# Second layer of a two-layer block: matmul operand pairs in float32r in place of float16

## The chip, the cores and the metric

The kernel runs on one core of one Trainium2 chip. The metric is the device time of an execution in microseconds. A core has TensorE (PE) for matmuls, VectorE (DVE), ScalarE (ACT), GpSimd (POOL) and SyncE (SP), which work side by side and wait for each other on semaphores. Matmuls read SBUF and accumulate in one of eight PSUM banks of 128 x 512 fp32.

## The reference

The input x is 1024 tokens of 512 values. Two layers are computed, each on the normalised input and added to x:

```python
x = L0_attn_x
xn = _layernorm(x, axis=-1)
x = x + _L0_attn_ref(xn, ...) + _L0_ffn_ref(xn, ...)
xn = _layernorm(x, axis=-1)
x = x + _L1_attn_ref(xn, L1_attn_mask, L1_attn_weight, L1_attn_bias) + _L1_ffn_ref(xn, L1_ffn_U1, ...)
return x
```

The first layer (a small model of width 64 and depth 4, and a feed-forward of ternary weights, 512 to 1792) is not touched by the change. The second layer is

```python
# _L1_attn_ref: weight 512 x 512, kept in the 32 x 32 blocks whose mask is on
out = jnp.einsum('bsk,nk->bsn', data, w) + bias
# _L1_ffn_ref: RANK 128, INTER 1376
P = jnp.einsum('bsh,hr->bsr', x, U1)
H = jnp.einsum('bsr,rf->bsf', P, V1) + b1
gate, up = (H[..., :INTER], H[..., INTER:])
act = jax.nn.silu(gate) * up
Z = jnp.einsum('bsi,ir->bsr', act, U2)
out = jnp.einsum('bsr,rh->bsh', Z, V2) + b2
```

## The kernel before

Tokens lie in two blocks b of 512, each of four tiles t of 128. `dense_order` writes out the order of the dense work: for each block 14 pairs of steps gate and up, then the down product in 16 pieces; then, for the second layer, 11 steps ("hidden", b, i), the masked product ("attn", b, t) and ("out", b, t). `build_order` puts everything else (casts, the small model, norms, transposes) between these steps at positions that tables of numbers give. Every engine walks the same list and runs its own part of each step, so each engine's order is fixed.

An exact fp32 operand is split in two float16 parts. ACT writes the high part of an activation (yh L866, ph L914, acth L818, zh L929), and DVE (yl L1007, plow L1160, zl L1175) or POOL (actl L1308) writes what is left of it. For weights DVE casts the high part (L1125), POOL the rest (L1323); these are U1, V1, U2, V2 and the masked W. `three_passes` then multiplies high by high (L596), high by low (L597) and low by high (L598). All five products of the second layer go through it: u1, gate and up of hidden (V1), `low_rank_down` (U2, three units of lag behind hidden), attn (Wh, Wl) and out (V2). All have 512 moving columns. Transposes of fp32 tiles are L590 and L676, and L754 is the one plain fp32 product.

In hidden step i PE computes both halves of unit i, ACT takes silu (L921), DVE multiplies (hid, L1169), ACT writes acth, POOL actl, and PE's U2 product of the unit waits for hid_lo, which actl raises. POOL also holds the remaining weight parts (Wl, V2l) and the bias additions (L1298).

Tiles of the second layer share SBUF with dead tiles of the first (`overlay`). V1's parts lie over the gate and up weights, so a cast of V1's piece i waits until the up product of block 1 that last reads what lies there is done.

## Time and profile before

| | us |
|---|---|
| median of 3 runs | 274.41 |
| lowest, highest | 273.94, 274.42 |
| the profiled execution | 274.41 |
| its span | 271.6 |

| engine | busy us | share of the span |
|---|---|---|
| PE, matmuls | 262.9 | 97% |
| PE, weight loads (overlap matmuls) | 136.9 | 50% |
| DVE | 188.1 | 69% |
| ACT | 129.3 | 48% |
| POOL | 148.4 | 55% |

The times of the profile begin with the span. A matmul's recorded time runs to its modelled end in the pipeline, so neighbours overlap, and the distance between two starts is what one occupies. The second layer fills the part from about 194 us to the end.

### The profile page before, as it was taken

Reading aid. Unit: us, or ns where it says so; the run is one execution under the profiler, and the core shown is the slowest. Engines: PE = TensorE matmul, PEld = TensorE weight load, DVE = VectorE, ACT = ScalarE, POOL = GpSimd, SP = SyncE. Lnnn points to the kernel's source line nnn. Section 1 sums busy time; section 2 is a strip of 40 time slices with the busy share of each in tenths; the row PEclk is TensorE's granted clock in tenths of the full one; section 3 lists DMA queues with packets and bytes.
Section 4 is the critical chain, followed back from the end, with each engine's and each line's share of the span. In section 5 each row is a group of like instructions: output and inputs, shape, how many; then the busy total and the mean of one; then the engine's idle time right before and its main releaser. Section 6 shows DMA issues by size and latency. Waiting matters only on the chain.

```text
span 271.6 us, 4677 instructions
## 1 busy us (share of the span) xinstructions
PE 262.9 (97%) x1678; PEld 136.9 (50%) x1678; DVE 188.1 (69%) x299; ACT 129.3 (48%) x222; POOL 148.4 (55%) x182
## 2 busy tenths in 40 slices
PE   7599999999999999999999999999999999999994
PEld 2395455555545555555454554564444445444441
DVE  4688878968865888686888678888568595533314
ACT  2524487736455246574767451450176412356500
POOL 5987945396731172628456563414189990066920
PEclk9999999999999999999999999999999999999999
DMA  6999997101020010300120203100200002200004
GB/s 196 275 287 244 255 207 125 40 2 31 7 80 1 2 39 0 80 0 0 40 80 17 68 1 118 39 0 2 61 18 0 0 4 77 80 0 0 0 0 154
DMA packets 12037, 17.86 MB, mean 66 GB/s; under 512 B 880, under 2 KB 6768, under 8 KB 12016
## 3 DMA queue, kind: packets, MB, share of 16 engines
q1 hardware_dynamic: 6624, 12.23, 14.0%
q0 software_dynamic: 4960, 4.98, 11.5%
q10 hardware_dynamic: 432, 0.38, 0.4%
q8 instruction: 13, 0.21, 0.3%
q14 instruction: 8, 0.07, 0.1%
HBM read 20.46 MB, written 2.10 MB: 83 GB/s over the span
## 4 chain that ended last, share of the span: by engine, by line
PE 92%; DMA 3%; DVE 1%; ACT 1%; SPq 1%; issue 0%; DVEq 0%
PE bank L745 18%; PE bank L629 18%; PE bank L628 18%; PE bank L596 9%; PE bank L598 9%; PE bank L597 9%; DMA stage<-in_gate 3%; PE bank L676 3%; PE bank L590 2%; PE bank L707 2%; PE bank L697 1%; PE bank L696 1%; PE bank L665 1%; DVE X L1181 1%; PE bank L684 1%; PE bank L718 1%
## 5 line engine op out<-in xcount | busy, mean ns | idle before, releaser
L1302 POOL TENSOR_TENSOR hidl<-hid,hidh 128x512 f16<-128x512 f32 x28 | 33.0, 1178 | 31.3 <-ACT hidh L811 31.1
L628 PE MATMUL bank<-xh,gatew 128*128 128x512 f16 (+1 forms) x136 | 43.8, 341 | 2.2 <-ACT gatew L852 2.2
L628 PE MATMUL bank<-xh,upw 128*128 128x512 f16 (+1 forms) x136 | 43.9, 341 | 0.0
L629 PE MATMUL bank<-xl,upw 128*128 128x512 f16 (+1 forms) x136 | 43.8, 341 | 0.0
L629 PE MATMUL bank<-xl,gatew 128*128 128x512 f16 (+1 forms) x136 | 43.8, 341 | 0.0
L745 PE MATMUL bank<-downw,hidh 128*128 128x512 f16 x112 | 42.5, 379 | 0.0
L745 PE MATMUL bank<-downw,hidl 128*128 128x512 f16 x112 | 42.4, 379 | 0.0
L1206 POOL TENSOR_TENSOR root<-var,powers 128x4 f32<-128x4 f32 (+1 forms) x25 | 23.8, 956 | 31.8 <-DVE var L1048 31.2
L1308 POOL TENSOR_TENSOR actl<-hid,acth 128x512 f16<-128x512 f32 (+1 forms) x22 | 25.5, 1165 | 25.8 <-ACT acth L818 25.4
L906 ACT ACTIVATE silu<-bank,early 128x512 f32<-128x512 f32 x28 | 19.3, 688 | 27.4 <-PE bank L629 26.6
L1169 DVE SCALAR_TENSOR_TENSOR hid<-bank,early,silu 128x512 f32<-128x512 f32 (+1 forms) x22 | 16.5, 750 | 18.3 <-ACT silu L921 15.6
L921 ACT ACTIVATE silu<-bank,early 128x512 f32<-128x512 f32 (+1 forms) x22 | 15.1, 688 | 21.1 <-PE bank L598 20.8
L1137 DVE SCALAR_TENSOR_TENSOR hid<-bank,early,silu 128x512 f32<-128x512 f32 x28 | 21.0, 751 | 4.1 <-PE bank L629 3.4
L628 PEld LDWEIGHTS bank<-xh,gatew 128*128 128x128 f16 x136 | 13.3, 98 | 13.7 <-issue 2.4
L811 ACT ACTIVATE hidh<-hid 128x512 f16<-128x512 f32 x28 | 17.6, 627 | 4.7 <-DVE hid L1137 4.7
L629 PEld LDWEIGHTS bank<-xl,gatew 128*128 128x128 f16 x136 | 13.3, 98 | 11.3
L628 PEld LDWEIGHTS bank<-xh,upw 128*128 128x128 f16 x136 | 13.3, 98 | 10.9
L629 PEld LDWEIGHTS bank<-xl,upw 128*128 128x128 f16 x136 | 13.3, 98 | 10.9
L745 PEld LDWEIGHTS bank<-downw,hidh 128*128 128x128 f16 x112 | 11.0, 98 | 11.8
L745 PEld LDWEIGHTS bank<-downw,hidl 128*128 128x128 f16 x112 | 11.0, 98 | 11.9
L596 PE MATMUL bank<-ph,V1h 128*128 128x512 f16 (+1 forms) x44 | 16.7, 379 | 0.2 <-DVE plow L1160 0.2
L896 ACT ACTIVATE yffh<-bank,early 128x512 f16<-128x512 f32 x16 | 11.0, 688 | 12.2 <-PE bank L697 12.2
(183 smaller groups left out, 563.0 us busy)
## 6 DMA issues: line engine op xcount, KB each, us to landing
X<-in_x SPq DMA_DIRECT2D x7, 256.0 KB, 11.9
downw<-in_down POOLq DMA_DIRECT2D x2, 896.0 KB, 19.0
out_x<-X SPq DMA_DIRECT2D x7, 256.0 KB, 2.0
stage<-in_v SPq DMA_DIRECT2D x6, 256.0 KB, 2.7
gatew<-in_gate POOLq DMA_DIRECT2D x1, 1024.0 KB, 15.0
upw<-in_up POOLq DMA_DIRECT2D x1, 1024.0 KB, 19.5
stage<-in_mask SPq DMA_DIRECT2D x4, 256.0 KB, 2.7
stage<-in_weight SPq DMA_DIRECT2D x4, 256.0 KB, 3.0
```

Of the source, the lines that this page charges most:

```text
L596: pe.matmul(dst, lhs[0], rhs[0], start=first, stop=False)
L597: pe.matmul(dst, lhs[0], rhs[1], start=False, stop=False)
L598: return pe.matmul(dst, lhs[1], rhs[0], start=False, stop=last)
L628: pe.matmul(bank_of(key)[:, c], w, xh[b][:, k, c], start=(k == 0), stop=False)
L629: mm = pe.matmul(bank_of(key)[:, c], w, xl[b][:, k, c], start=False, stop=(k == KT - 1))
L745: mm = pe.matmul(bank_of(key)[:], part[:, f, t * P:(t + 1) * P], codes["down"][:, f, :], start=(f == 0 and part is hidh), stop=(f == FT - ...
L811: act.activation(hidh[:, n % FT, :], hid[:, n % UNITS, :], ACT.Copy).then_inc(hid_hi, 1)
L906: act.activation(silu[:, n % UNITS, :], bank_of(step)[:], ACT.Silu, scale=col("gate_s", f)).then_inc(silu_ready, 1)
L1137: emit(dve.scalar_tensor_tensor(out=hid[:, n % UNITS, :], in0=bank_of(step)[:], scalar=col("up_s", f), in1=silu[:, n % UNITS, :], op0=ALU. ...
L1206: pool.tensor_tensor(root[i][:, t:t + n], var[i][:, t:t + n], powers[:, 0, t:t + n], ALU.pow).then_inc(root_ready[i], 1)
L1302: pool.tensor_tensor(hidl[:, n % FT, :], hid[:, n % UNITS, :], hidh[:, n % FT, :], ALU.subtract).then_inc(hid_lo, 1)
L1308: pool.tensor_tensor(actl[0:K, n % UNITS, :], hid[0:K, n % UNITS, :], acth[0:K, n % UNITS, :], ALU.subtract).then_inc(hid_lo, 1)
```

## The change

The operand pairs of the second layer get the type float32r (4 bytes, single-pass) in place of float16: yh, yl, U1, V1, U2, V2, W, ph, plow, acth, actl, zh and zl. The three passes and all counts of instructions stay. Where a float32r tile is read by a subtraction it is read as float32. V1's parts take twice the bytes, so that piece i now lies over two steps' gate and up weights, and its cast waits for up(1, 2i+1). With the larger tiles of the second layer the overlays shift (ph lies over both xs, Wl over the second block's small tiles).

```diff
--- before.py
+++ after.py
@@ -28,6 +28,7 @@
 F32 = mybir.dt.float32
+F32R = mybir.dt.float32r
 F16 = mybir.dt.float16
@@ -312,21 +313,21 @@
         centre16 = sb("centre16", [P, DIM], F16)
         r0 = overlay([("xh0", KT * BT, F16), ("xl0", KT * BT, F16), ("winp", 2 * KT * DIM, F16),
                       ("w2p", 2 * DEPTH * FH * DIM, F16)],
-                     [("yh0", KT * BT, F16), ("yl0", KT * BT, F16)])
-        r5 = overlay([("xh1", KT * BT, F16), ("xl1", KT * BT, F16)], [("U2h", IT * RANK, F16)])
-
-        r6 = overlay([(f"xs{b}", BT, F16) for b in range(NBLK)], [("ph", BT, F16)])
+                     [("yh0", KT * BT, F32R), ("yl0", KT * BT, F32R)])
+        r5 = overlay([("xh1", KT * BT, F16), ("xl1", KT * BT, F16)], [("U2h", IT * RANK, F32R)])
+
+        r6 = overlay([(f"xs{b}", BT, F16) for b in range(NBLK)], [("ph", BT, F32R)])
         xs = [r6[f"xs{b}"][:] for b in range(NBLK)]
 
         r1 = overlay([("gatew", FT * D, F16), ("upw", FT * D, F16)],
-                     [("V1h", FT * D, F16), ("V1l", FT * D, F16)])
+                     [("V1h", FT * D // 2, F32R), ("V1l", FT * D // 2, F32R)])
         r2 = overlay([("hidh", FT * BT, F16), ("hidl", FT * BT, F16)],
-                     [("yh1", KT * BT, F16), ("yl1", KT * BT, F16),
-                      ("acth", UNITS * BT, F16), ("actl", UNITS * BT, F16)])
+                     [("yh1", KT * BT, F32R), ("yl1", KT * BT, F32R),
+                      ("acth", UNITS * BT, F32R), ("actl", UNITS * BT, F32R)])
         r3 = overlay([("downw", FT * D, F16)],
-                     [("V2h", D, F16), ("V2l", D, F16), ("zh", BT, F16), ("zl", BT, F16),
+                     [("V2h", D, F32R), ("V2l", D, F32R), ("zh", BT, F32R), ("zl", BT, F32R),
                       ("bias", 2 * D, F32)])
-        U2l = sb("U2l", [P, IT * RANK], F16)
+        U2l = sb("U2l", [P, IT * RANK], F32R)
         mini = []
         for b in range(NBLK):
             mini += [(f"lno{b}", TPB * P, F32), (f"sh{b}", BT, F16), (f"sl{b}", BT, F16),
@@ -334,12 +335,12 @@
         r4 = overlay(mini + [("rot", DEPTH * SEQ, F32), ("rot_t", 2 * SEQ, F32),
                              ("fine", DEPTH * 2 * (ROOTN + 1), F32), ("coarse", DEPTH * 2 * (ROOTN + 1), F32),
                              ("turned", 2 * DEPTH * ROOTN, F32), ("prod", DEPTH * 2 * ROOTN, F32)],
-                     [("Wh", KT * D, F16), ("Wl", KT * D, F16)])
-        U1h, U1l = sb("U1h", [P, KT * RANK], F16), sb("U1l", [P, KT * RANK], F16)
+                     [("Wh", KT * D, F32R), ("Wl", KT * D, F32R)])
+        U1h, U1l = sb("U1h", [P, KT * RANK], F32R), sb("U1l", [P, KT * RANK], F32R)
         silu = sb("silu", [P, UNITS, BT])
         hid = sb("hid", [P, UNITS, BT])
         tmp = sb("tmp", [P, D])
-        plow = sb("plow", [P, BT], F16)
+        plow = sb("plow", [P, BT], F32R)
         st = sb("st", [P, TPB, 6])
         nmr = sb("nmr", [P, 2, TPB])
         mv = sb("mv", [P, TPB, 2])
@@ -1004,7 +1005,7 @@
                     dve.wait_ge(yt_hi, b * TPB + t + 1)
                     c = slice(t * P, (t + 1) * P)
                     src = bank_of(step)[:].rearrange("p (k n) -> p k n", k=KT)
-                    emit(dve.tensor_tensor(yl[b][:, :, c], src, yh[b][:, :, c],
+                    emit(dve.tensor_tensor(yl[b][:, :, c], src, yh[b][:, :, c].bitcast(F32),
                                            ALU.subtract), yt_lo)
                 elif kind == "table" and step[1] == 0:
                     dve.wait_ge(tables_ready, 1)
@@ -1114,7 +1115,7 @@
                     else:
                         src = src.bitcast(F32)
                         if what == "V1":
-                            wait_full(dve, ("up", 1, i))
+                            wait_full(dve, ("up", 1, 2 * i + 1))
                         if what == "U2":
                             wait_full(dve, ("up", 1, FT - 1))
                         if what == "V2":
@@ -1157,7 +1158,7 @@
                                                   in1=X[:, n, :], op0=ALU.mult, op1=ALU.add), wo_added[b])
                 elif kind == "u1":
                     dve.wait_ge(p_hi, step[1] + 1)
-                    emit(dve.tensor_tensor(pl, bank_of(step)[:], ph, ALU.subtract), p_lo)
+                    emit(dve.tensor_tensor(pl, bank_of(step)[:], ph.bitcast(F32), ALU.subtract), p_lo)
                 elif kind == "hidden":
                     _, b, i = step
                     n = unit1(b, i)
@@ -1172,7 +1173,7 @@
                                                   op0=ALU.add, op1=ALU.mult), hid_ready)
                 elif kind == "zcopy":
                     dve.wait_ge(z_hi, step[1] + 1)
-                    emit(dve.tensor_tensor(zl, banks[RING][:], zh, ALU.subtract), z_lo)
+                    emit(dve.tensor_tensor(zl, banks[RING][:], zh.bitcast(F32), ALU.subtract), z_lo)
                 elif kind == "out":
                     _, b, t = step
                     n = b * TPB + t
@@ -1306,7 +1307,7 @@
                     K = rows_of(step[2])
                     pool.wait_ge(hid_hi, n + 1)
                     pool.tensor_tensor(actl[0:K, n % UNITS, :], hid[0:K, n % UNITS, :],
-                                       acth[0:K, n % UNITS, :], ALU.subtract).then_inc(hid_lo, 1)
+                                       acth[0:K, n % UNITS, :].bitcast(F32), ALU.subtract).then_inc(hid_lo, 1)
                 elif kind == "wmask":
 
                     cast, nb = ("w", step[1]), D // MB
@@ -1321,7 +1322,7 @@
                     hi, lo = split[step[1]]
                     pool.wait_ge(part_hi, n + 1)
                     pool.tensor_tensor(lo[:, c0:c1], stage[:, slot(step[1:]), 0:c1 - c0].bitcast(F32),
-                                       hi[:, c0:c1], ALU.subtract).then_inc(part_lo, 1)
+                                       hi[:, c0:c1].bitcast(F32), ALU.subtract).then_inc(part_lo, 1)
 
 
 def kernel(**inputs):
```

On DVE, at the first cast of V1, the order is the same and only the awaited bank differs. Before (hid is the product of silu and up, lno and var belong to the small model; the names behind "waits" are semaphores, psum_full4 that of up(1,1)'s bank):

```order
L1056 TENSOR_TENSOR lno<-bank,root 128x4x64 [waits root_ready0,masked]
L1048 TENSOR_REDUCE var<-sq 128x4 [waits sq_ready1,ln_ready0]
L1125 CAST V1h<-stage 128x512 [waits psum_full1,stage_in0,var_ready1]
L1137 SCALAR_TENSOR_TENSOR hid<-bank,early,silu 128x512 [waits silu_ready,psum_full4,hid_lo,part_hi]
L1067 TENSOR_TENSOR xs<-bank,xs 64x512 [waits y_ready0,hid_ready]
```

After, at the same place of DVE's queue:

```order
L1057 TENSOR_TENSOR lno<-bank,root 128x4x64 [waits root_ready0,masked]
L1049 TENSOR_REDUCE var<-sq 128x4 [waits sq_ready1,ln_ready0]
L1126 CAST V1h<-stage 128x512 [waits psum_full4,stage_in0,var_ready1]
L1138 SCALAR_TENSOR_TENSOR hid<-bank,early,silu 128x512 [waits silu_ready,psum_full4,hid_lo,part_hi]
L1068 TENSOR_TENSOR xs<-bank,xs 64x512 [waits y_ready0,hid_ready]
```

The cast has not moved; it now waits for the same bank as the hid behind it.

## Rows read from the trace of the kernel before

**Rows 1.** The page: clock granted in 40 slices, and the last chain by engine.

```profile
PEclk9999999999999999999999999999999999999999
...
PE 92%; DMA 3%; DVE 1%; ACT 1%; SPq 1%; issue 0%; DVEq 0%
```

**Rows 2.** PE's waits: who waited for whom: us in total, times, longest.

```profile
PE bank L596 <- DVE plow L1160: 0.2, 1, 0.2
```

**Rows 3.** Timeline of PE: start us, us, engine, line, op, names, shapes, count.

```profile
215.66 0.38 PE L598 MATMUL bank<-Wh,yl 128*128 128x512 f16 x1
...
216.52 0.38 PE L596 MATMUL bank<-acth,U2h 128*128 128x512 f16 x1
```

**Rows 4.** Line L596 over the whole span: length, PE busy (count), weight loads (count).

```profile
0.00:271.60 271.60, 43.22 (x114) 11.23 (x114) 1.00 0.26 66
```

**Rows 5.** Timeline of PE: fp32 transposes in a row (weights 128*128 or 128*64).

```profile
160.69 1.04 PE L676 MATMUL bank<-early,lno 128*64 128x128 f32 x8
...
221.06 0.60 PE L590 MATMUL bank<-early,XN 128*128 128x128 f32 x4
...
224.09 1.04 PE L590 MATMUL bank<-early,XN 128*128 128x128 f32 x8
```

**Rows 6.** Timeline of PE and its weight loads (PEld) around the plain fp32 product.

```profile
169.98 0.38 PE L697 MATMUL bank<-xs,W1l 128*128 128x512 f16 x1
169.98 0.41 PEld L754 LDWEIGHTS bank<-msum,late 128*128 128x128 f32 x2
170.19 0.33 PE L754 MATMUL bank<-msum,late 128*128 128x64 f32 x2
...
170.36 0.38 PE L745 MATMUL bank<-downw,hidh 128*128 128x512 f16 x1
```

**Rows 7.** Line L754, ns min/median/max; then an f16 load group: busy us, mean ns.

```profile
L754 PEld LDWEIGHTS bank<-msum,late x2: 190/190/190, 170.0 to 170.2; 128*128 128x128 f32 x2
L754 PE MATMUL bank<-msum,late x2: 219/247/275, 170.2 to 170.2; 128*128 128x64 f32 x2
...
L745 PEld LDWEIGHTS bank<-downw,hidh 128*128 128x128 f16 x112 | 11.0, 98 | 11.8
```

**Rows 8.** Timeline at the first cast of V1, PE and DVE.

```profile
109.32 0.38 PE L629 MATMUL bank<-xl,upw 128*128 128x512 f16 x1
109.39 0.59 DVE L1125 CAST V1h<-stage 128x512 f16<-128x512 f32 x1
...
111.68 0.68 DVE L1067 TENSOR_TENSOR xs<-bank,xs 64x512 f16<-64x512 f32 x1 [0.92 <-ACT bank L888]
```

**Rows 9.** Groups of ACT and DVE by shape: busy us, mean ns, idle before.

```profile
L906 ACT ACTIVATE silu<-bank,early 128x512 f32<-128x512 f32 x28 | 19.3, 688 | 27.4 <-PE bank L629 26.6 <-DVE hid L1137 0.7
...
L896 ACT ACTIVATE yffh<-bank,early 128x512 f16<-128x512 f32 x16 | 11.0, 688 | 12.2 <-PE bank L697 12.2
...
L1076 DVE TENSOR_TENSOR yffl<-bank,yffh 128x512 f16<-128x512 f32 x16 | 11.1, 692 | 4.1 <-ACT bank L898 3.9
...
L1087 DVE TENSOR_TENSOR bank<-bank,rot 128x512 f32<-128x512 f32 x8 | 5.6, 700 | 2.0 <-ACT bank L875 1.9
```

**Rows 10.** Three lines of POOL: ns min/median/max, first and last start.

```profile
L1308 POOL TENSOR_TENSOR actl<-hid,acth x22: 1148/1157/1341, 198.0 to 257.3; 128x512 f16<-128x512 f32 x20, 96x512 f16<-96x512 f32 x2
...
L1290 POOL TENSOR_TENSOR X<-X,bc x8: 1259/1269/1273, 55.8 to 101.2; 128x512 f32<-128x512 f32 x8
...
L1298 POOL TENSOR_TENSOR X<-X,bias x8: 1263/1300/1457, 218.9 to 258.4; 128x512 f32<-128x512 f32 x8
```

**Rows 11.** Timeline of POOL, then of PE, in the hidden steps of block 0.

```profile
205.24 2.46 POOL L1308 TENSOR_TENSOR actl<-hid,acth 128x512 f16<-128x512 f32 x2
...
208.77 1.16 POOL L1308 TENSOR_TENSOR actl<-hid,acth 128x512 f16<-128x512 f32 x1
...
207.46 0.38 PE L596 MATMUL bank<-acth,U2h 128*128 128x512 f16 x1
...
211.34 0.38 PE L596 MATMUL bank<-acth,U2h 128*128 128x512 f16 x1
```

## The prediction

> **What bounds the kernel now.** I read the page first: 92% of the chain that ended last is PE, and the granted clock is 0.9 or more of full speed in all slices [rows 1]. Then the waits: after the start PE idles once, 0.2 us, for plow [rows 2]. So the second layer, like the first, runs at the pace at which matmuls start, and other engines count only where they make PE wait. The durations of matmuls (379 ns) overlap and are no price; the price is the distance of two starts. In the stream of the second layer that is 215.66, 215.88, ... 216.52: 0.216 us each, which is 512 columns at 2.4 GHz (0.2133) and 2 ns [rows 3]. The reader should next look at what fp32 operands do to that distance, and at POOL, whose low parts feed the U2 products of hidden [rows 11].
>
> **What is changed on PE.** The second layer's operands become float32r, and no instruction is added, removed or moved; the three passes stay. They are L596, L597 and L598 with 114 matmuls each [rows 4], 342 in all, or 342 x 0.216 = 73.9 us of PE. Every nanosecond that float32r adds to one start distance costs 0.34 us, all of it on the path. Two prices are unknown, since no row of the trace shows a float32r product.
>
> The first is the **streaming** of 512 columns of 4 bytes. Two fp32 neighbours stand in the trace. Transposes of 128 fp32 columns start 0.109 us apart: four of them last 0.60 us and eight 1.04, and eight with only 64 weight columns last 1.04 too [rows 5]. As halving the weights changes nothing, the moving side sets that: 0.109 (0.44 / 4) is some 260 cycles for 128 columns, two cycles a column. If that is what any 4-byte column costs, float32r doubles: 1024 cycles, 0.429 us. The other neighbour is the true fp32 product L754, 64 columns, which is two matmuls with two weight loads in the trace. It runs from 170.19 to the start of the next matmul at 170.36, 0.17 us or about 400 cycles for twice 64 columns [rows 6]. In the built program of the change one float32r product is one weight load and one matmul, as many as the f16 product had (1678 and 1678 in both programs), and it carries another fp32 mode than the transposes and L754, which share one. I read this as follows: the shared mode streams a high and a low part of each value, hence two cycles a column, and float32r streams one part. Two matmuls of two parts in L754 are then 4 x 64 = 256 cycles (0.107 us), and the rest of the 0.17 is the wait for its second weights; at two cycles for each part it would be 512 cycles, 0.213 us, more than there is. So I take 0.216 us for float32r, no change, and keep 0.429 as the upper end. Below 0.216 there is nothing: 512 columns at one per cycle are the same 512 cycles in f16.
> The Trainium skill (FP8 and Floating Point Precision, TensorE Precision Notes) tells of the same parts: true FP32 takes four passes, the reduced-precision form reads 4 bytes and truncates. Its page Perfetto Trace Analysis (Engine Utilization) halves the array's rate for FP32_LOW_HIGH alone; by that rule float32r adds 0 us. The trace has no row that settles it.
>
> The second is the **weight load**. The f16 one lasts 98 ns, that of a plain fp32 product 190 [rows 7], so float32r may add 92 ns to each. A load starts with the matmul ahead of it and has 0.216 us to hide in. The row that decides is L754: its first load starts at 169.98 beside the 512-column matmul L697, and its matmul starts on time at 170.19, 0.21 later [rows 6]. So I cost 342 longer loads at nothing; the cover is the 512-column matmul ahead, or a transpose of 0.109 us in three places. If it were gone, a load of 190 ns less the 98 of now would show 92 ns each, 31.5 us. Where PE restarts after its one wait, for plow [rows 2], the 92 ns are bare: +0.1 us.
> The Trainium skill speaks against the change here (TensorE: Matmul & The Clock Gate, Weight-path perf modes): fast weight load is off for FP32 input. The trace agrees, 190 ns against 98; what it costs hangs on the cover alone.
>
> **DVE and ACT.** ACT writes 4-byte outputs at the f16 price: 688 ns for silu in f32 and for yffh in f16 [rows 9]. DVE operations from PSUM with two inputs are 692 ns into f16 and 700 into f32 [rows 9], +8 ns. The 14 casts into float32r may become slower than those into f16, at most to the 0.70 us of the other DVE operations; they are spread, and no PE wait hangs on them. V1's high part now covers two gate blocks per piece, so cast i waits for up(1, 2i+1) and not up(1, i). Only the first is touched: it ran from 109.39, and the last matmul of up(1,1) starts at 109.32 and lasts to 109.70 [rows 8], so DVE holds about 0.35 us. Behind it stand hid of up(1,1), which needs the same bank, and xs L1067, which had 0.92 us of idle for ACT before it. So the delay ends there: 0. For the five later casts DVE has read up(1, 2i+1) already.
>
> **POOL.** Its low parts (22 actl and 14 pieces of weights) now read f32, f32 and write 4 bytes. Rows for both forms: 1157 ns with f16, 1269 for X+bc in f32 throughout [rows 10], so +0.11 us each. In 198 to 216 us POOL is the second engine of the loop: U2's product for unit i cannot start before actl(i). Unit 4 ends at 205.24 + 1.16 = 206.40 and its weights load at 207.46 - 0.22 = 207.24 [rows 11]: 0.84 us to spare, seven operations into the row, 7 x 0.11 = 0.77. Unit 6 ends at 208.77 + 1.16 = 209.93, needed at 211.34 - 0.22 = 211.12: 1.19 to spare, tenth operation, 1.10. Both still fit, by less than 0.1 us. Later POOL has gaps and recovers. So 0, with 0 to 0.2 left open. A gain is excluded: no form with more bytes is quicker in these rows.
>
> **The sum.** 274.41 of the profiled execution, equal to the median (its span 271.6 and 2.8 around it), + 0 stream + 0.1 restart + 0 DVE + 0 POOL = 274.5 us.
>
> **Rivals.**
> Two cycles a column for any 4-byte stream. For it: both fp32 groups whose rate can be read show it. Against it: L754's 0.17 us and the different mode. It gives 342 x 0.213 = 72.8 us, less 0.2 of waits that vanish: 347 us. Slower. 10%.
> Weight loads that don't hide: the float32r load is not pulled ahead of a running float32r matmul. For it: no row has a 4-byte load beside a 4-byte stream of 512 columns. Against it: the loads of the transposes start with the matmul before, too, and the fp32 load before L754 hid. 274.4 + 31.5 = 306 us; a few ns each would be 275 to 278. 4%.
> POOL turns into the bound of the hidden loop, in place of PE, at 198 to 216 us. It decides from 0.12 us more per operation (0.84 / 7, 1.19 / 10), just above the 0.11 that I take. For it: X+bias reached 1457 ns [rows 10], +0.30. At that, unit 6 is 10 x 0.30 = 3.0 late, less 1.19: 1.8 us of PE waiting, 276.3 us. Against it: median +0.11. Slower. 10%.
> That the change does not do what it says (that float32r is run as full fp32 in two pairs of load and matmul) is excluded by the count of instructions.
>
> **How the numbers follow.** The forecast, full rate and hidden loads, has 76%: of it 66% within 0.2% of 274.4 (0.55 us, about what a measurement of this kernel can tell from no change), 8% slower by small waits, 2% faster by scatter. Slower is 8 + 10 + 10 + 4 = 32%. The range leaves out the two large rivals (14%) and some of the scatter: 274.0 to 276.5, its top from POOL's upper bound.
>
> **What would show it.** Starts of L596 to L598 0.216 us apart confirm the stream, 0.429 refute it. Weight loads of them at 190 ns with PE never idle confirm the cover; start distances between 0.22 and 0.31 refute it. actl at 1.27 us, with no PE wait on POOL at 207 to 212 us, confirms the third; a wait of PE for actl L1308's line refutes it. The first V1h cast should start only after up(1,1) is full, with no wait of PE behind it. The forecast is wrong above all if the transposes' two cycles a column were the price of 4 bytes and not of two parts.

## The result and the profile after

| | before | after |
|---|---|---|
| median, us | 274.42 (273.94 to 274.66, 4 runs) | 278.97 (278.63 to 279.73, 4 runs) |
| ratio, 95% interval | | 1.0172 [1.0146, 1.0198] |
| profiled execution, us | 274.41, span 271.6 | 279.64, span 276.9 |

The change makes the kernel 1.7% slower. The forecast was 274.5 with a range up to 276.5; the result lies 4.5 us above the one and 2.5 above the other. The page of the kernel after answers to [rows 1]: busy times, granted clock, chain by engine, and one of the costly groups (line numbers are one higher than before, so L596 to L598 are now L597 to L599).

```profile
PE 268.3 (97%) x1678; PEld 167.0 (60%) x1678; DVE 189.7 (69%) x299; ACT 129.1 (47%) x222; POOL 153.5 (55%) x182
...
PEclk9999999999999999999999999999999999999999
...
PE 92%; DMA 3%; DVE 1%; SPq 1%; ACT 1%; issue 0%; DVEq 0%
...
L597 PE MATMUL bank<-ph,V1h 128*128 128x512 f32 (+1 forms) x44 | 17.6, 400 | 0.1
```

The number of matmuls and of weight loads is 1678 each, as before, the clock is whole and the chain is as much PE's as before. PE's waits, which answer to [rows 2], are all in the start of the kernel:

```profile
PE bank L629 <- ACT gatew L853: 1.6, 1, 1.6
PE bank L591 <- DVE XN L990: 1.5, 1, 1.5
PE bank L636 <- DVE ones L956: 1.0, 1, 1.0
PE bank L591 <- ACT XN L833: 0.8, 1, 0.8
```

No engine makes PE wait in the second layer, not even for plow. So the time must be in the matmuls. The windows show in which part (length; busy and count of PE, PEld, DVE, ACT, POOL; clock; DMA share; GB/s):

```profile
14.00:184.00 170.00, 169.98 (x1234) 93.41 (x1235) 133.74 (x216) 92.50 (x162) 92.57 (x109) 1.00 0.29 70
184.00:276.90 92.90, 89.29 (x398) 69.03 (x395) 48.37 (x66) 31.45 (x52) 51.12 (x40) 1.00 0.08 29
```

Up to 184 us the work is that of before (1234 matmuls in 14 to 184 us against 1235); the part with the float32r products got the 5.3 us by which the span grew (in the kernel before it is 184.00 to 271.60, with 83.82 us of PE and 38.91 of weight loads). Within it, the timeline of PE answers to [rows 3]:

```profile
196.46 0.40 PE L597 MATMUL bank<-ph,V1h 128*128 128x512 f32 x1
196.69 0.40 PE L598 MATMUL bank<-plow,V1h 128*128 128x512 f32 x1
196.92 0.40 PE L599 MATMUL bank<-ph,V1l 128*128 128x512 f32 x1
197.16 0.39 PE L597 MATMUL bank<-ph,V1h 128*128 128x512 f32 x1
```

The starts are 0.23 us apart, not 0.216. The weight loads of the same stretch begin with the matmul ahead and end 40 ns before their own matmul starts:

```profile
196.46 0.19 PEld L598 LDWEIGHTS bank<-plow,V1h 128*128 128x128 f32 x1
196.69 0.19 PEld L599 LDWEIGHTS bank<-ph,V1l 128*128 128x128 f32 x1
```

One distance serves as the measure below, and I call it **the stretch**: from the start of the first plow product to that of the last V2 product; 329 products of the three passes start in it, and 16 transposes, and no engine makes PE wait. It is 194.72 to 267.64 = 72.92 us before and 195.31 to 272.99 = 77.68 after: +4.76 us, 14.5 ns a product. It repeats well: in two later kernels whose matmuls are those of before (pool_wide, pool_f32) it is 72.91 again. The rest of the +5.3 is 0.23 from U1's first products up to there and 0.36 ahead of them, where PE's products are those of before. POOL and DVE answer to [rows 10] and [rows 8]:

```profile
L1309 POOL TENSOR_TENSOR actl<-hid,acth x22: 1298/1306/1496, 198.7 to 262.1; 128x512 fp32r<-128x512 f32 x20, 96x512 fp32r<-96x512 f32 x2
```

```profile
110.19 0.43 DVE L1126 CAST V1h<-stage 128x512 fp32r<-128x512 f32 x1 [0.48 <-PE bank L630]
...
112.04 0.68 DVE L1068 TENSOR_TENSOR xs<-bank,xs 64x512 f16<-64x512 f32 x1 [0.63 <-ACT bank L889]
```

A low part now takes 1.31 us in the median against 1.157, and the cast costs DVE 0.43, as f16 casts of V1 did at 133.56 and 140.98 us before.

### The profile page after: what moved, and what is told of

Read it like the earlier page. It is cut to its first block, busy times and chain, and to the rows that moved or that the text cites. A ratio compares the mean times of both kernels' runs of the same rounds, so it can differ in the third digit from the quotient of the medians.

```text
span 276.9 us, 4677 instructions
## 1 busy us (share of the span) xinstructions
PE 268.3 (97%) x1678; PEld 167.0 (60%) x1678; DVE 189.7 (69%) x299; ACT 129.1 (47%) x222; POOL 153.5 (55%) x182
## 4 chain that ended last, share of the span: by engine, by line
PE 92%; DMA 3%; DVE 1%; SPq 1%; ACT 1%; issue 0%; DVEq 0%
PE bank L746 17%; PE bank L630 17%; PE bank L629 17%; PE bank L597 9%; PE bank L599 9%; PE bank L598 9%; DMA stage<-in_gate 3%; PE bank L677 3%; PE bank L591 2%; PE bank L708 2%; PE bank L698 1%; PE bank L697 1%; PE bank L666 1%; DVE X L1182 1%; PE bank L685 1%; PE bank L718 1%
## 5 line engine op out<-in xcount | busy, mean ns | idle before, releaser
L1309 POOL TENSOR_TENSOR actl<-hid,acth 128x512 fp32r<-128x512 f32 (+1 forms) x22 | 28.9, 1324 | 26.1 <-ACT acth L819 25.7
L597 PE MATMUL bank<-ph,V1h 128*128 128x512 f32 (+1 forms) x44 | 17.6, 400 | 0.1
L598 PE MATMUL bank<-plow,V1h 128*128 128x512 f32 (+1 forms) x44 | 17.4, 395 | 0.0
```

Of the source, the lines that this page charges most:

```text
L597: pe.matmul(dst, lhs[0], rhs[0], start=first, stop=False)
L598: pe.matmul(dst, lhs[0], rhs[1], start=False, stop=False)
L1309: pool.tensor_tensor(actl[0:K, n % UNITS, :], hid[0:K, n % UNITS, :], acth[0:K, n % UNITS, :].bitcast(F32), ALU.subtract).then_inc(hid_lo, 1)
```

## The experiments

The theories of this section: (S) the stream of float32r is itself slower than that of f16; (L) the longer weight load shows after all, a few ns each; (P) POOL, or other engines beside PE, slow it. The figures give the distance of two starts in the trace: last start less first start, over the count less one; where a group begins with a disturbed distance or two, the median instead.

**bench1: matmuls in a row, all else at rest.** Thirteen groups of 25 in the kernel after, ahead of hidden(1, 0):

```diff
+                for _ in range(REPS):
+                    once(V[:, 0:128], H)
+                for _ in range(REPS):
+                    once(V[:, 0:64], H)
...
+                    once(W1h[:, 0:128], W1h[:, 0:512])
...
+                    once(V16[:, 0:128], H16)
```

> The changed kernel with 13 groups of 25 equal matmuls put into PE's queue ahead of the first product of hidden(1,0); nothing reads their results, which lie in that product's bank before it starts anew. The span grows by about 66 us for that. Read is the start distance inside each group. In the changed kernel 512 float32r columns start 0.226 to 0.239 us apart, in f16 0.216. Theory S (the stream of 4-byte columns runs a few per cent slow): the surcharge falls with the columns, 0.015 at 512, 0.011 at 384, 0.008 at 256, 0.004 at 128, and does not change with 64 or 32 weight columns. Theory W (the longer weight load takes something from the matmul that runs beside it): the surcharge stays 0.015 from 512 down to 256 columns and falls with 64 and 32 weight columns to 0.007 and 0.004. Theory F (a fixed price per float32r matmul): 0.015 everywhere. The f16 groups give 0.216 and 0.109.

Median distances, ns: float32r of 512 columns 227; 64 weight columns 230, 32 of them 232; 384 columns 173, 256 columns 120, 128 columns 112; f16 of 512 columns 216, of 256 109; the upper two bytes of each float32r value as bf16 225; the same tile for both operands, other tiles, and 64 rows in place of 128: 227 each. So the surcharge is there with no other engine at work (P falls as its cause), and with weight loads of 109 ns (32 columns) as with 188 (L falls). The bf16 view is the surprise: two-byte data at 225, if only it lies 4 bytes apart. With the columns the surcharge doesn't fall as the expectation's theory S had it: it is 11 ns at 512 columns and still 11 at 256 (120 against 109), which is the shape of theory F, a price per matmul, though not its 15 ns. And 128 columns of float32r start 112 ns apart, where the theories had 70 at most. These loads last 190 ns, so they overlap more than the one matmul that I granted them as cover; whether they are what holds the 112 is open.

**two_bytes: the same spacing, without float32r's arithmetic.** In the whole kernel the three products read their operands so:

```diff
+                lhs, rhs = ([a.bitcast(BF16).rearrange("p (n two) -> p n two", two=2)[:, :, 1] for a in o]
+                            for o in (lhs, rhs))
```

> The changed kernel, except that the second layer's matmuls read only the upper two bytes of each float32r value, as bf16 with a step of two elements, so its products are coarser. Tiles, bytes written, casts, waits and POOL's longer operations are those of the changed kernel. If the 4.5 us are PE's float32r rate and weight load alone, this gives 274.5 us and weight loads of 98 ns. If they come from POOL, DVE, ACT or the wider overlays, it stays at 279. If a step of 4 bytes in SBUF is what slows PE's reads, it stays near 279 with start distances of 0.23 us and no wait of PE.

279.25 us (278.28 to 280.55), ratio 1.0166 [1.0116, 1.0215]. The timelines of PE and of its weight loads:

```profile
196.55 0.39 PE L601 MATMUL bank<-ph,V1l 128*128 128x512 bf16 x1
196.78 0.39 PE L599 MATMUL bank<-ph,V1h 128*128 128x512 bf16 x1
197.00 0.39 PE L600 MATMUL bank<-plow,V1h 128*128 128x512 bf16 x1
```

```profile
196.55 0.10 PEld L599 LDWEIGHTS bank<-ph,V1h 128*128 128x128 bf16 x1
```

Weight loads are back at 0.10 us, and the starts are still 0.225 apart. The stretch is 195.65 to 271.72 = 76.07 us, +3.15 over before: 9.6 of the 14.5 ns stand here without float32r and without its loads. (The median of its runs doesn't separate it from the kernel after; the stretch does.)

**v1_half: V1's products back in f16.** V1, ph and plow are f16 tiles again, with the casts' old waits; U1, W, U2 and V2 stay float32r.

```diff
-                     [("V1h", FT * D // 2, F32R), ("V1l", FT * D // 2, F32R)])
+                     [("V1h", FT * D, F16), ("V1l", FT * D, F16)])
...
-        plow = sb("plow", [P, BT], F32R)
+        plow = sb("plow", [P, BT], F16)
```

> The changed kernel with V1h, V1l, ph and plow in float16 again, the product of gate and up in hidden, 132 of the 342 float32r matmuls. If the price is per float32r matmul and additive, it takes back 132 x 0.0165 = 2.2 us: 276.8. If only some operands' distances matter (V1 ones are the slowest, 0.232 against 0.227 of attn), somewhat more, 276.5. If the loss comes from POOL and its waits, nothing comes back: 279.

277.52 us (276.76 to 279.77), ratio 1.0113 [1.0049, 1.0177]. The timeline of PE at a change from V1 to U2 and back:

```profile
207.50 0.40 PE L598 MATMUL bank<-actl,U2h 128*128 128x512 f32 x1
207.74 0.39 PE L599 MATMUL bank<-acth,U2l 128*128 128x512 f32 x1
207.97 0.39 PE L597 MATMUL bank<-ph,V1h 128*128 128x512 f16 x1
208.20 0.38 PE L598 MATMUL bank<-plow,V1h 128*128 128x512 f16 x1
208.41 0.38 PE L599 MATMUL bank<-ph,V1l 128*128 128x512 f16 x1
```

The stretch is 75.75 us: it gave back 1.93 of 4.76 us, 41%, where V1's products are 131 of the 329, 40%. The surcharge goes with the products, and nothing that V1's other tiles, casts and waits brought is seen beside it. (The median is 0.7 above the 276.8 expected, in runs that lie 3 us apart.)

**bench2: which operand, and columns or bytes?** Groups of 40, f16 unless named; A2 takes every second element, A4 every fourth:

```diff
+                for w, m in [(A2[:, 0:128], A[:, 0:512])] * REPS:
...
+                for w, m in [(A[:, 0:128], A2[:, 0:512])] * REPS:
...
+                for w, m in [(A[:, 0:128], A2[:, 0:256])] * REPS:
...
+                for w, m in [(A[:, 0:128], A4[:, 0:256])] * REPS:
```

> The changed kernel with ten groups of 40 equal matmuls and one of 13 triples put into PE's queue ahead of hidden(1,0); nothing reads their results. Known so far: float32r 0.2267 us apart at 512 columns and f16 0.216; bf16 with a step of two elements in both operands 0.225. The groups: float32r 512; f16 without steps; f16 with a step of two in the weights alone; in the moving operand alone; in both; moving alone with 256 columns; a step of four, moving alone, 256 columns; f16 256 without steps; float32r 320 columns; float32r with 96 weight columns; and float32r triples of the kernel's own kind (V1h by ph, V1h by plow, V1l by ph) with no other engine at work. Theory M (the moving side pays for 4 bytes per column, once per matmul): 0.225 with the step in the moving operand alone, 0.216 with it in the weights alone, 0.118 at 256 columns and 0.118 or more with a step of four, float32r 320 columns 0.146. Theory W (the weight side pays): the reverse, 0.225 with the step in the weights alone. For the triples: if the 0.232 of hidden comes from other engines using SBUF beside it they come down to 0.227; if from changing operands they stay at 0.230 to 0.232.

The rows of single lines (ns min/median/max of a duration, first and last start): plain f16; spread weights; spread moving operand; the same with 256 columns; 256 columns 8 bytes apart.

```profile
L611 PE MATMUL bank<-W1h x40: 379/379/390, 245.9 to 254.3; 128*128 128x512 f16 x40
...
L613 PE MATMUL bank<-W1h x40: 379/379/379, 254.5 to 262.9; 128*128 128x512 f16 x40
...
L615 PE MATMUL bank<-W1h x40: 386/387/388, 263.1 to 271.9; 128*128 128x512 f16 x40
...
L619 PE MATMUL bank<-W1h x40: 273/274/276, 281.2 to 285.6; 128*128 128x256 f16 x40
...
L621 PE MATMUL bank<-W1h x40: 384/405/405, 285.7 to 294.5; 128*128 128x256 f16 x40
```

(254.3 - 245.9) / 39 = 0.215 for plain f16 and as much with spread weights; 8.8 / 39 = 0.226 with the moving operand spread; 4.4 / 39 = 0.113 for half the columns; and 0.226 again when these 256 columns lie over 2048 bytes. So the weights' spacing is free, and the moving operand has a second price beside its columns. float32r of 320 columns has 147, and with 96 weight columns 0.230. Triples of the kernel's own kind (V1h, V1l, ph, plow), in this quiet stretch, took 8.8 / 38 = 0.232, as in hidden: the part above 0.226 isn't from other engines either.

**bench3: sizes between.** The same with other steps and widths:

```diff
+                for w, m in [(V[:, 0:16], H)] * REPS:
...
+                for w, m in [(A[:, 0:128], A3[:, 0:256])] * REPS:
...
+                for w, m in [(A[:, 0:128], A8[:, 0:128])] * REPS:
```

> The changed kernel with eight groups of 40 equal matmuls ahead of hidden(1,0); nothing reads their results. Theory B: a matmul occupies the longer of its columns at one per cycle plus 2 ns (0.216 for 512) and of the bytes that the moving operand spans in a partition at 9.1 bytes per ns (2048 bytes 0.225, as 512 steps of 4 bytes and 256 steps of 8 both showed). It expects, in f16: 256 columns with a step of three (1536 bytes) 0.169; 128 columns with a step of eight (2048 bytes) 0.225; 384 columns with a step of two (1536 bytes) 0.169. Its rival, that a step costs a fixed price or a factor per column, expects 0.163 to 0.175, 0.113, and 0.173. For what float32r pays beyond the bytes (0.227 to 0.232 against 0.225): theory L, the weight load of 4-byte elements beside the stream, expects 0.225 to 0.226 for the f16 groups with 96 weight columns, whose load is not the fast one, and 0.225 to 0.227 for float32r with 16 weight columns; if it is the mode of the matmul or its alternation with any load, 16 weight columns stay at 0.230. float32r with 448 columns (1792 bytes, 0.197 by bytes) and 384 (1536, 0.169): 2 to 6 ns above.

256 columns 6 bytes apart (1536 bytes) 172 ns; 128 columns 16 bytes apart (2048 bytes) 226; 512 columns 4 bytes apart with 96 weight columns 225; float32r of 448 columns 202 and of 384 columns 173. float32r with 16 weight columns, whose load lasts 95 ns, has 0.2315: shorter loads don't take the surcharge away.

```profile
L610 PEld LDWEIGHTS bank<-ph,V1h x40: 93/95/96, 237.4 to 246.3; 128*16 128x16 f32 x40
L610 PE MATMUL bank<-ph,V1h x40: 388/396/411, 237.4 to 246.5; 128*16 128x512 f32 x40
```

One group, 384 f16 columns 4 bytes apart (L620), began while 1.2 GHz was granted and ended at 2.4. Its starts are 320 ns apart in the first part, which is 384 columns at 1.2 GHz, and 169 to 171 in the second. So at the lower clock the columns bind, and at the higher one the spacing.

**bench4: bytes, pieces or crossings.** 2048 bytes are 128 pieces of 16 bytes, and every group so far went through its pieces in order, once. This run parts the three readings:

```diff
+                far = B[:, 0:2048].rearrange("p (n s) -> p n s", s=16)[:, :, 0]
+                hop = B[:, 0:256].rearrange("p (line e) -> p e line", e=8)
+                hop2 = B[:, 0:512].rearrange("p (line q e) -> p q line e", q=4, e=2)
...
+                for n in range(REPS):
+                    pe.matmul(bank[:], V[:, 0:128], (H, L)[n % 2], start=True, stop=True)
```

> The kernel after with nine groups of 42 extra matmuls ahead of hidden(1,0), one line each; their results are overwritten. Groups 1 to 5 (bf16, 2-byte elements) ask what 2048 bytes at 0.2256 us stand for: bytes spanned; pieces of 16 bytes touched (128 at 1.76 ns); or crossings, each step into another piece. (1) 512 columns side by side: 0.216 by all. (2) 128 columns 32 bytes apart: 0.451 by bytes, 0.2256 by pieces or crossings. (3) 64 columns 32 bytes apart: 0.2256 by bytes, 0.113 else. (4) 256 columns from 32 pieces, each in another piece than the last: 0.109, by crossings 0.451. (5) 512 columns from 64 pieces, each pair in another piece: 0.216, by crossings 0.451. Groups 6 to 9 ask for the rest of float32r's surcharge (0.227 with equal operands, 0.232 in the kernel's triples): (6) float32r, weights change, moving the same; (7) weights the same, moving alternates; (8) 2-byte read in steps of two, weights change: 0.2256 if the rest is float32r's own; (9) float32r, equal operands, accumulating in threes. Whichever of 6, 7, 9 is at 0.231 or more names the cause. The Trainium skill (SBUF, State Buffer, Door 1: The DMA port swizzle) states 16-byte cachelines and a penalty for each access that crosses to a new line; by that groups 4 and 5 would be at 0.451.

The rows of groups 1, 2, 4 and 5, by line:

```profile
L612 PE MATMUL bank<-V1h x41: 379/379/379, 239.7 to 248.3; 128*128 128x512 bf16 x41
...
L614 PE MATMUL bank<-V1h x42: 391/412/412, 248.5 to 258.0; 128*128 128x128 bf16 x42
...
L618 PE MATMUL bank<-V1h x42: 629/632/633, 263.2 to 281.7; 128*128 128x256 bf16 x42
...
L620 PE MATMUL bank<-V1h x42: 629/629/632, 282.2 to 300.7; 128*128 128x512 bf16 x42
```

Group 2 spans 4096 bytes and takes 9.5 / 41 = 0.232, not 0.451: bytes spanned fall. Group 3 has 64 columns in 64 pieces and takes 0.118. (Both are 5 to 6 ns above what was expected, 0.2256 and 0.113; why is open.) That the pieces have 16 bytes shows too: columns 16 bytes apart (0.226) and 32 bytes apart (0.232) cost nearly the same, those 8 bytes apart half of it. Groups 4 and 5 read 512 and 1024 bytes but step into another piece 256 times each, and both take 18.5 / 41 = 0.451: pieces touched fall, **crossings** stand. 0.4517 / 256 = 1.76 ns each. The windows show that TensorE's clock has no part in it: 1.2 GHz was granted in the first of these two stretches (group 4) and 2.4 in the second (group 5), at the same distance.

```profile
268.00:273.00 5.00, 5.00 (x12) 1.37 (x11) 0.00 (x0) 0.00 (x0) 0.00 (x0) 0.50 0.00 0
...
287.00:292.00 5.00, 5.00 (x12) 1.27 (x11) 0.00 (x0) 0.00 (x0) 0.00 (x0) 1.00 0.00 0
```

The Trainium skill (SBUF — State Buffer, Door 1: The DMA port swizzle) names SBUF's cachelines of 16 bytes and says that an access which goes over to a new line pays, so that 4 fp32 or 8 bf16 elements side by side share one. The runs agree and put a price to it, 1.76 ns; its further remark, that two hits in a line bring full bandwidth, they don't bear out here: with two, 256 columns took 0.226 against 0.109 side by side, and 1, 2 and 4 elements in each of 128 pieces took 0.226, 0.226 and 0.225 (bench3, bench2, bench1).

For the rest of float32r's surcharge: changing weights 0.227 (L622), accumulation in threes 0.227 (L628), and alternating between ph and plow as the moving operand 225 to 240 ns in a repeating pattern, 9.3 / 40 = 0.231 (L624). The last is the one that the kernel does, and two_bytes alternated in the same way at 0.225 to 0.227. But alternation isn't the cause by itself. float32r with 16 to 96 weight columns has 0.230 to 0.232 with one moving tile. And the masked product of the kernel after changes its moving tile just as hidden does (Wh, Wl, Wh) and runs at 0.227 for long stretches:

```profile
216.63 0.39 PE L597 MATMUL bank<-Wh,yh 128*128 128x512 f32 x1
216.86 0.39 PE L598 MATMUL bank<-Wl,yh 128*128 128x512 f32 x1
217.09 0.39 PE L599 MATMUL bank<-Wh,yl 128*128 128x512 f32 x1
217.31 0.39 PE L597 MATMUL bank<-Wh,yh 128*128 128x512 f32 x1
```

Some rows of equal float32r products also begin at 224 to 236 ns and settle at 226 to 227 only after five to ten of them (bench1, bench2). What decides between 0.227 and 0.232 is open.

**halves: would smaller products pay less?** Each product split in two of 256 columns:

```diff
+                for w, m, begin, end in ((0, 0, first, False), (0, 1, False, False), (1, 0, False, last)):
+                    for c in (slice(0, D // 2), slice(D // 2, D)):
+                        mm = pe.matmul(dst[:, c], lhs[w], rhs[m][:, c], start=begin and c.start == 0,
+                                       stop=end, skip_group_check=True)
```

> The changed kernel with each float32r matmul of 512 moving columns split into two of 256 with the same weights: 684 instead of 342. Theory F, a fixed price per float32r matmul: the pair takes 2 x 0.1194 = 0.239 us instead of 0.231 (0.2267 to 0.232), so 342 x 0.008 = 2.7 us more than the changed kernel, 281.7; in f16 a split would cost 342 x 0.0025 = 0.9. Theory S, a price per column: the pair costs the columns' price once, 342 x 0.0025 = 0.9 us more, 279.9.

281.72 us (281.05 to 284.06), ratio 1.0278 [1.0211, 1.0344]; the stretch is 80.37, +7.45. The timeline of PE, two halves in a row:

```profile
196.56 0.40 PE L599 MATMUL bank<-ph,V1l 128*128 128x256 f32 x2
196.80 0.39 PE L599 MATMUL bank<-ph,V1h 128*128 128x256 f32 x2
```

A pair takes 0.24, more than the whole's 0.232. The price per matmul (theory F) had forecast this time, 281.7; the price per column had 279.9. So float32r pays a part of its surcharge once per matmul, whatever its columns, and smaller products pay it more often.

**halves_2b: the same split on the two-byte view of two_bytes.**

```diff
+                lhs, rhs = ([a.bitcast(BF16).rearrange("p (n two) -> p n two", two=2)[:, :, 1] for a in o]
+                            for o in (lhs, rhs))
```

> The kernel of the upper two bytes (bf16 with a step of two elements, coarser products) with each matmul of 512 moving columns split into two of 256. Theory B: 256 columns span 1024 bytes, 0.1134, a pair 0.2268 against 0.2257 unsplit, so 342 x 0.0011 = 0.4 us more than that kernel, 278.6 to 279.6. If every matmul with 4 bytes per column pays a fixed price of 9 ns, the pair takes 2 x 0.118 = 0.236, 3.6 us more: 282 to 283. The difference to the split float32r kernel (281.7) is what float32r pays beyond the bytes, about 342 x 2 x 0.006 = 4 us, by theory B's account of it.

277.79 us (277.65 to 279.14), ratio 1.0148 [1.0110, 1.0185]; the stretch 76.62, 0.55 over two_bytes (0.4 was expected), at 113 to 114 ns for each half. The median lies below the 278.6 to 279.6 expected, which went out from the 279.25 of two_bytes. Splitting costs the two-byte view next to nothing (1.7 ns a pair) and float32r 8.2 (2.69 us over 329), so a small cost of float32r for each matmul is shown beside the crossings, 119.5 against 113 ns at 256 columns. It can come from the stream or from the loads of 188 ns, which have only 0.12 us of matmul each to hide in; this pair doesn't tell which.

**pool_wide: POOL's wider operations at the f16 pace (a miss).** The kernel before, with POOL's low parts of act, W and V2 as f32, f32 to float32r into tiles that nothing reads:

```diff
-                    pool.tensor_tensor(actl[0:K, n % UNITS, :], hid[0:K, n % UNITS, :],
-                                       acth[0:K, n % UNITS, :], ALU.subtract).then_inc(hid_lo, 1)
+                    pool.tensor_tensor(wide[0:K, n % UNITS, :], hid[0:K, n % UNITS, :],
+                                       hid[0:K, n % UNITS, :], ALU.subtract).then_inc(hid_lo, 1)
```

> The kernel before, with float16 matmuls, but POOL's low parts of the second layer's activations in hidden, of W and of V2 take the form they have in the changed kernel: f32 minus f32 into float32r, here of a value minus itself into tiles that nobody reads. The products read the high part where they read that low part, so the output lacks it. PE keeps its 0.216 us. The changed kernel showed 1.306 us per operation, 0.15 above the f16 form, while PE had become slower. The third rival of the prediction says that POOL decides from 0.12 us on: at 0.15 the tenth operation is 1.5 us late against 1.19 to spare, so PE waits 0.3 to 0.5 us in 205 to 213 us and the time is 274.7 to 274.9. If POOL has more room than the rows told, no wait of PE stands there and the time is 274.4.

274.31 us (273.64 to 275.39), ratio 1.0000 [0.9978, 1.0022]. That says nothing, for POOL wasn't loaded:

```profile
L1311 POOL TENSOR_TENSOR wide<-hid x22: 1035/1041/1047, 198.1 to 257.2; 128x512 fp32r<-128x512 f32 x20, 96x512 fp32r<-96x512 f32 x2
```

With one tile as both inputs the operation takes 1.04 us, less than the f16 form's 1.157. The experiment had to be made again with a second tile.

**pool_f32 and pool_late.** The first subtracts a tile that stands still (`still`); the second also puts a small operation of 24 columns ahead of each low part (pool_late against pool_wide):

```diff
+                    pool.tensor_tensor(more[0:K, n - 28, :], hid[0:K, n % UNITS, 0:24], still[0:K, 0:24], ALU.subtract)
                     pool.tensor_tensor(wide[0:K, n % UNITS, :], hid[0:K, n % UNITS, :],
-                                       hid[0:K, n % UNITS, :], ALU.subtract).then_inc(hid_lo, 1)
+                                       still[0:K, :], ALU.subtract).then_inc(hid_lo, 1)
```

> The f16 kernel of before, with POOL's low parts of act and of the last two layers' weights (27 operations in 187 to 258 us) replaced by an operation of the form of after, f32 and f32 from two different tiles to float32r, into tiles that nothing reads. The products take the high part in place of the low one, so what is computed differs in these products and PE has the same matmuls at the same f16 pace. In pool_wide both inputs were the same tile, and the trace shows these operations at 1.04 us, quicker than the 1.157 of before, so that run did not load POOL. Here they should last about 1.30 us as in after, 0.15 over before. By the prediction's own arithmetic (0.84 us of room in seven operations, 1.19 in ten) that makes PE wait 0.2 to 0.3 us at 207 to 212 us: 274.6 to 274.8, with a wait of PE for actl's line. If POOL has more room than the rows of before told, no wait and 274.4. If POOL were a cause of the 4.5 us of after, 276 or more.

> pool_f32 with a second, small operation of POOL (24 columns, f32 and f32 to f32) ahead of each of the 22 low parts of act, so that each low part takes about 0.2 us more: some 0.35 over before. What is computed differs as in pool_f32. It looks for the point from which POOL makes the f16 kernel's PE wait. The prediction put it at 0.12 us an operation and priced 0.30 at 1.8 us; at 0.35 the same arithmetic gives 10 x 0.35 - 1.19 = 2.3 us, 276.7, with PE waiting on POOL's line at 207 to 213 us. If there is more room than that, 274.4 to 275.

pool_f32: 273.67 us (273.35 to 274.87), ratio 0.9987 [0.9967, 1.0007]. Its low parts last 1.27 us, 0.11 more than before and not the 0.15 that was aimed at, and the only wait of PE in the second layer is the one of before, for plow:

```profile
L1312 POOL TENSOR_TENSOR wide<-hid,still x22: 1253/1270/1454, 197.7 to 257.3; 128x512 fp32r<-128x512 f32 x20, 96x512 fp32r<-96x512 f32 x2
```

```profile
PE bank L600 <- DVE plow L1164: 0.2, 1, 0.2
```

pool_late: 276.00 us (274.99 to 276.42), ratio 1.0060 [1.0036, 1.0083]. Now PE waits on POOL, first at unit 4's U2 product (waits of the whole run, then the timeline):

```profile
PE bank L601 <- POOL wide L1314: 1.0, 3, 0.6
```

```profile
206.90 0.38 PE L603 MATMUL bank<-ph,V1l 128*128 128x512 f16 x1
207.86 0.39 PE L601 MATMUL bank<-acth,U2h 128*128 128x512 f16 x1 [0.58 <-POOL wide L1314]
...
212.12 0.39 PE L601 MATMUL bank<-acth,U2h 128*128 128x512 f16 x1 [0.20 <-POOL wide L1314]
```

The stretch is 74.65, +1.73 us; in pool_f32 it is 72.91. So the f16 kernel has room for +0.11 us an operation and not for some +0.3 (two low parts in a row start 1.42 us apart); where between them the room ends wasn't measured. In the kernel after there is more room still, since nine products of a hidden unit take 2.08 us (202.71 to 204.79 in its timeline) in place of 1.94.

## Why the prediction was wrong

**The step that failed** is the streaming term: "So I take 0.216 us for float32r, no change". It rests on columns alone: float32r "streams one part" of each value, one cycle a column, as f16 does. What it should have held is +14.5 ns a product. 342 products at 14.5 ns are 5.0 us, against a zero in the sum; the medians differ by 4.55. The runs divide the 14.5:

| share of a product's +14.5 ns | ns | from |
|---|---|---|
| crossings of 16-byte pieces: 128 x 1.76 = 225.3, measured 225 to 226, in place of 216 | 9.6 | two_bytes, bench2, bench4 |
| float32r at its quickest, 227 in place of 225.5 | some 1.5 | bench1, bench4 |
| float32r at 0.231 to 0.233 in place of 0.227, in the products of U1, V1 and U2; less of it in those of W and V2 | the rest, some 3.4 on average | kernel after, bench2, bench4; cause open |

For f16 and bf16 a matmul takes the longer of two times, to within 6 ns in all groups: its columns at one per cycle of the granted clock, and its crossings at 1.76 ns. Eight f16 columns share a piece and take 3.3 ns at 2.4 GHz, so the crossing is hidden with nearly half to spare. Four float32r columns take 1.67 ns, just less than the 1.76 of the crossing: the change moved the product from the one limit to the other, by 4%. float32r itself adds to that: 5 ns at 448 columns, 4 at 384, 6 at 320, 7 at 256 (119.5 against 112.6 for 64 crossings). At 128 columns it takes 112 ns, twice what columns or crossings give, and this is open. None of it is seen in an f16 product of the kernel before. I had asked only how many cycles an element takes; I hadn't asked how the operand gets there.

**"Weight loads hidden": right**, and by more than the argument said. They last 188 to 190 ns in place of 98, with no idle time of PE; two_bytes has loads of 0.10 us and still 0.225, and 16 weight columns don't help. The rival that came nearest in size ("a few ns each would be 275 to 278") had a mechanism that two_bytes rules out for the larger part, 9.6 of the 14.5 ns; the forecast's test, distances between 0.22 and 0.31 refute the cover, couldn't tell the two apart, since a slower stream gives them too.

**Two cycles a column: refuted**, 0.231 and not 0.429. That float32r is another mode than the transposes' stands for 512 columns. That those stream two parts of a value is not shown: float32r of 128 columns starts every 112 ns, the transposes' 128 columns every 109. So the transposes' distance may be a bound of short matmuls with fp32 weights, and it was no sure evidence for two cycles a column. Crossings don't explain it either (32 of them are 56 ns).

**POOL.** +0.11 us was taken for float32r outputs, +0.15 was measured in the kernel after, and no wait followed. The rival that it binds was put "from 0.12 us more per operation". pool_f32 (+0.11, nothing) and pool_late (some +0.3, waits at the places named, units 4 and 6) bracket that, and don't test 0.12 itself. The arithmetic gave pool_late 2.3 us and 1.73 came. The mechanism exists, but not at the price of this change.

**DVE, ACT, the restart: right.** V1's cast waited for up(1, 1) and nobody behind it was late. The restart for plow, costed at +0.1, is not in PE's waits any more; the weight load alone lists 0.5 us for plow. The first product of V1 and the first with plow start at their usual distance after down's last (0.44 us for the two, 194.87 to 195.31), so no restart is left to pay.

**The range** held unknown costs of the stream as zero or double, with nothing between. Two end points with a reason each are not bounds: the term was 342 times an unmeasured number, 0.34 us for each ns, and deserved a spread of some ns on its own.

## What to carry to other kernels

Where matmuls of 512 columns bind, wider elements are not free, even at one column per cycle: count how often the moving operand steps into another 16 bytes of its partition, at 1.76 ns, against its columns at the granted clock. Two-byte elements side by side are far from that limit, four-byte ones just over it, and spacing in f16 weights cost nothing. float32r has a few ns for each matmul on top, so short products pay more of it. A term that multiplies an unmeasured duration by hundreds needs a spread of its own, and an experiment that loads an engine counts only once its trace shows that the engine was loaded.

## What the runs showed of the hardware that I had not expected

- Crossings of 16-byte pieces by the moving operand cost 1.76 ns each, at 1.2 as at 2.4 GHz of TensorE's clock (bench4: 0.4517 us for 256 of them, with 256 and with 512 columns). A piece that was read before costs as much as a new one.
- float32r matmuls of 128 columns start 0.112 us apart with weight loads of 190 ns each: a load overlaps more than one matmul. Their distance is twice what 128 columns take at 2.4 GHz.
- float32r of 512 columns runs at 0.227 in long rows of equal matmuls and in much of the masked product, and at 0.230 to 0.233 when ph and plow alternate as the moving operand or when the weights have 16 to 96 columns; changing the weights costs nothing.
- POOL's subtraction of 512 columns takes 1.04 us if both inputs are the same tile and 1.27 if they are two tiles.
